# Second attention of a four-layer gated network: row normalisation on another engine, scatters by a table, shorter routing steps

## The chip, the cores and the metric

One core of one Trainium2 chip. The metric is device time of one execution in microseconds (us), median of several runs; lower is better. Five engines work side by side, each through its own list of instructions, and wait for each other by semaphores: TensorE (PE), VectorE (DVE), ScalarE (ACT), GpSimd (POOL) and SyncE (SP, which issues DMAs).

## What is computed

64 sequences of 64 tokens with 128 features pass four layers, each a cross attention with 16 heads and a feed-forward net, both added to x through a tanh gate:

```python
x = x + tanh(g_xattn[1]) * _L1_xattn_ref(ctx, layernorm(x), ctx, mask, ...)   # causal attention, x gives the keys
x = x + tanh(g_ffn[1])   * _L1_ffn_ref(layernorm(x), router_w, router_b, w1, w2, w3)
```

The change lies in the second layer. Its attention normalises each row of x, and its feed-forward net is a mixture of 8 experts: every token picks the two experts with the highest router score, takes the next free place in each (a running count over all tokens, up to a capacity), and a token whose place is over the capacity keeps its own row in place of the expert's:

```python
scores = x_flat @ router_w + router_b
top_scores, assign = top_k(scores, 2)
onehot = one_hot(assign, 8)                          # token, choice, expert
pos = cumsum(cumsum(onehot, axis=0), axis=1)         # place within the expert
mask = onehot * (pos < cap)                          # cap = 1024
grouped = ...                                        # rows of x by expert and place
h = gelu((grouped @ w2) * (grouped @ w1));  eo = h @ w3
out = where(kept, eo[e_id, p_id], x) weighted by softmax(top_scores)
```

## The kernel before

The 4096 tokens are 32 tiles of 128 rows; x stays in SBUF (`x_sb`). An attention stage runs as a software pipeline, `attention_order`: in half t every engine works on several tiles at once, in an order written out by hand. In half t TensorE makes the scores of tile t, VectorE their maximum (L1976) and the difference to it (L1982, two parts), TensorE transposes that (L777), ScalarE takes the exponent one half later (L1084), TensorE multiplies with the values (L735), and the output is added to x in half t+3 (VectorE L1636). Tile t+3's rows are normalised in half t into `xn` (two buffers), which TensorE transposes in the half after (L672).

In the second attention (`attention(1)`, halves 0 to 34) the same halves carry the start of the mixture, so that it needn't wait for the end of the stage. After the residual of tile t-3, VectorE takes its mean and variance (L1936, L1945, L1954), GpSimd the power -0.5 of the variance (`rstd`, L1240), and in the next half VectorE writes the normalised row into `xn_all` (L1699, `normalise_routed`) before it turns to the maximum of its own half. TensorE makes router logits of it. Batches of 8, 8, 6, 5 and 5 tiles are then routed in four steps by VectorE, each at the end of a half ahead of the maximum: the first choice, the second, places (`place`, from counts that TensorE sums), and rows (`find_rows`). The steps for batches 0 to 2 fall in halves 13 to 16, 21 to 24 and 27 to 30, those of batches 3 and 4 around and behind the end of the loop. GpSimd then writes each token's row to its two places in a buffer in memory, an indirect DMA of 128 rows each (`scatter`, L1264): 64 in all, two per tile.

GpSimd's half in the loop: the scatter of choice 0 (after VectorE's differences of the half before), `xn` (L1407), the scatter of choice 1, the bias added to x (L1428), `rstd`. Two scatters stand in each of halves 17 to 34, and 28 behind the loop. SyncE waits for all 64 before it loads the experts' rows (`sm<-slots`); GpSimd multiplies them (L1474), TensorE transposes them (L803) and multiplies them with the weights (L812). Behind the loop VectorE adds the tokens over capacity to x, a loop over 32 tiles (L2034).

## Time and profile before

| what | value |
|---|---|
| median of 3 runs | 1075.32 us (1074.9 to 1075.91) |
| profiled execution, its own time | 1080.05 us |
| its span in the trace | 1078.2 us |
| granted TensorE clock, mean | 0.901 |
| busy share of the span | PE 83%, DVE 81%, ACT 63%, POOL 54% |
| second attention with what belongs to it | about 228 to 390 us of the span |
| scatters behind the loop | 395 to 431 us |

The shares are averages over stages with different limits, so they are read by stretches of the span and then by single halves. A row of the view in order of time gives the start, the duration, the engine, the line and the operation, what is written and read, and in brackets the idle time ahead of it and what ended it. "issue" there is time in which the engine waited for nothing that the profile shows.

### The profile page before, as it was taken

The numbers are of one execution on the slowest core, as the hardware profiler recorded it, in microseconds if no ns is written. First come the engines' busy times: TensorE is split into PE (matmuls) and PEld (weight loads), VectorE is DVE, ScalarE is ACT, GpSimd is POOL, SyncE is SP. The second block draws the span as 40 slices with busy tenths as digits, with TensorE's granted clock in tenths as the row PEclk, the third lists the DMA queues.
The fourth block names the chain that finished last, engine by engine and source line by source line (L and its number), as shares of the span: only waits on it lengthen the run. The fifth ranks groups of instructions, "written<-read, shape, count | busy, mean of one in ns | idle before, by whom it ended". The sixth has DMA issues, their size and how long they took to land.

```text
span 1078.2 us, 30008 instructions
## 1 busy us (share of the span) xinstructions
PE 899.7 (83%) x11463; PEld 696.7 (65%) x11481; DVE 877.8 (81%) x2299; ACT 678.5 (63%) x1740; POOL 579.9 (54%) x691
## 2 busy tenths in 40 slices
PE   8999999999999952699959999978889999634453
PEld 5888879988887741466538787854447777412232
DVE  5989987878899972556658888869978999799997
ACT  5878864367776720245437777768867888644553
POOL 6444402253357677222088877425563688667744
PEclk9999999999999976699979999989999999755555
DMA  8760000000000011465311111000000000000000
GB/s 219 180 245 2 3 2 2 2 2 2 3 17 27 27 40 50 121 178 165 94 36 32 31 26 32 13 1 2 2 2 2 2 3 2 2 5 16 15 21 25
DMA packets 60527, 44.43 MB, mean 41 GB/s; under 512 B 15196, under 2 KB 55781, under 8 KB 59366
## 3 DMA queue, kind: packets, MB, share of 16 engines
q1 hardware_dynamic: 55718, 34.09, 10.8%
q0 software_dynamic: 4096, 8.34, 2.7%
q8 instruction: 90, 1.47, 0.6%
q14 instruction: 47, 0.39, 0.1%
q10 hardware_dynamic: 576, 0.13, 0.1%
HBM read 23.73 MB, written 18.87 MB: 40 GB/s over the span
## 4 chain that ended last, share of the span: by engine, by line
PE 59%; DVE 23%; issue 6%; POOL 4%; ACT 3%; DVEq 2%; DMA 1%; POOLq 0%; another core or an unknown queue 0%; SPq 0%; ACTq 0%
PE ps L777 10%; PE ps L735 9%; PE ps L708 6%; PE ps L618 4%; PE ps L749 4%; DVE rowmax L1976 3%; PE ps L528 3%; PE ps L812 3%; PE ps L821 3%; PE ps L813 3%; PE ps L672 2%; DVE sm L1982 2%; PE ps L688 2%; PE ps L628 2%; DVE big L1848 2%
## 5 line engine op out<-in xcount | busy, mean ns | idle before, releaser
L1976 DVE TENSOR_REDUCE rowmax<-ps 128x16 f32<-128x1024 f32 x128 | 155.6, 1216 | 29.2 <-PE ps L708 27.9
L1084 ACT ACTIVATE pr<-ps 128x512 f32<-128x512 f32 x256 | 139.0, 595 | 58.8 <-PE ps L777 56.0
L1982 DVE TENSOR_TENSOR sm<-ps,rowmax 128x512 f32<-128x512 f32 x256 | 165.0, 686 | 3.4
L777 PE MATMUL ps<-cst,sm 128*128 128x128 f32 x1024 | 143.4, 280 | 16.0 <-DVE sm L1982 12.5
L735 PE MATMUL ps<-vbd,pr 128*64 128x18 f32 x4096 | 142.0, 212 | 1.6 <-issue 1.0
L735 PEld LDWEIGHTS ps<-vbd,pr 128*64 128x64 f32 x4096 | 134.2, 138 | 6.3 <-ACT pr L1084 1.6
L777 PEld LDWEIGHTS ps<-cst,sm 128*128 128x128 f32 x1024 | 111.5, 141 | 36.5 <-issue 24.8
L1407 POOL TENSOR_SCALAR xn<-x_sb,mv_all,rstd_all 128x128 f32<-128x128 f32 x122 | 98.8, 810 | 36.6 <-PE ps L672 29.2
L963 ACT ACTIVATE qbd<-ps,bqp,cst 128x128 f32<-128x128 f32 x256 | 104.8, 464 | 6.2 <-PE ps L688 2.4
L1248 POOL DMA_INDIRECT big<-expert_out,row_g x64 | 68.5, 1070 | 48.7 <-DMA expert_out<-xn_all 22.8
L1264 POOL DMA_INDIRECT slots<-xn_all,row_s x64 | 65.0, 1015 | 35.8 <-DVE sm L1982 17.0
L1240 POOL TENSOR_TENSOR rstd_all<-mv_all,cst 128x1 f32<-128x1 f32 x64 | 36.1, 567 | 77.9 <-DVE mv_all L1954 37.7
L908 PE MATMUL ps<-wT,xqT_both 128*128 128x512 bf16 x56 | 26.7, 628 | 57.9 <-ACT xqT_both L1049 55.9
L1254 POOL TENSOR_TENSOR rstd_all<-mv_all,cst 128x1 f32<-128x1 f32 x60 | 34.6, 577 | 63.7 <-DVE mv_all L1948 53.1
L1021 ACT ACTIVATE vbd<-ps 64x128 f32<-64x128 f32 x192 | 53.4, 278 | 23.0 <-PE ps L528 15.8
L1098 ACT ACTIVATE oT<-ps 128x128 f32<-128x128 f32 x128 | 35.5, 277 | 48.0 <-PE ps L681 45.7
L1278 POOL TENSOR_TENSOR q_out<-q_r,q_s 128x1280 bf16<-128x1280 f32 (+2 forms) x18 | 37.9, 2107 | 49.7 <-DVE q_r L1781 43.3
L1636 DVE SCALAR_TENSOR_TENSOR x_sb<-ps,tg,x_sb 128x128 f32<-128x128 f32 x192 | 54.7, 290 | 10.4 <-PE ps L886 7.6
L749 PE MATMUL ps<-wo,oT 128*128 128x128 f32 x256 | 61.6, 323 | 1.4 <-ACT oT L1098 1.4
L528 PE MATMUL ps<-wv,ctxT 128*64 128x64 f32 x1024 | 53.7, 235 | 3.8 <-ACT big L976 3.8
L1474 POOL TENSOR_TENSOR hid<-sm 128x512 f32<-128x512 f32 x16 | 23.1, 1445 | 62.5 <-DMA sm<-slots 62.5
L1915 DVE RECIPROCAL rden<-ps 128x16 f32<-128x16 f32 x128 | 32.5, 254 | 25.8 <-PE ps L749 10.2
(314 smaller groups left out, 2347.9 us busy)
## 6 DMA issues: line engine op xcount, KB each, us to landing
slots<-hT SPq DMA_DIRECT2D x8, 1024.0 KB, 12.0
sm<-slots SPq DMA_DIRECT2D x32, 256.0 KB, 3.2
expert_out<-xn_all SPq DMA_DIRECT2D x16, 256.0 KB, 2.9
ew<-in_L_ffn_w SPq DMA_DIRECT2D x24, 128.0 KB, 2.6
out<-x_sb SPq DMA_DIRECT2D x32, 64.0 KB, 1.5
slots<-xn_all,row_s POOLq DMA_INDIRECT x64
big<-expert_out,row_g POOLq DMA_INDIRECT x64
x_sb<-in_x SPq DMA_DIRECT2D x1, 512.0 KB, 4.5
```

The source lines that it names most:

```text
L528: last = nc.tensor.matmul(dst[a * S:(a + 1) * S, b * S:(b + 1) * S].rearrange("p (r w) -> p r w", r=RG), ctxT[:, t * P + b * S:t * P + (b ...
L708: last = nc.tensor.matmul(bank(0, r)[:, b * P:(b + 1) * P], qbd[x][rows, b * S:(b + 1) * S, :].rearrange("d q h -> d (q h)"), keys[rows, : ...
L735: last = nc.tensor.matmul(dst[:, :, h2, :], probs[:, h2, :], heads[:, :, h2, :], start=True, stop=True, skip_group_check=True)
L749: last = nc.tensor.matmul(mixed[:, M_Y], oT[x][:, :], wo[l][:, :], start=True, stop=(l != 2))
L777: last = nc.tensor.transpose(turned[b][:, r * P:(r + 1) * P], sm[x][:, c:c + P], ident)
L963: last = nc.scalar.activation(qbd[y][:, :, a], src[:, P:2 * P], ACT.Identity, scale=parity[:, a:a + 1], bias=bqp[l][:, a:a + 1])
L1084: nc.scalar.activation(pr[y][:, b, :], turned[b], ACT.Exp, scale=SCALE).then_inc(p_ready[y], 1)
L1248: nc.gpsimd.indirect_dma_start(got[i % 2][s][:, k, :], None, eo_d, bass.IndirectOffsetOnAxis(ap=row_g[:, k, t:t + 1].bitcast(U32), axis=0) ...
L1264: nc.gpsimd.indirect_dma_start(slots_d[c], bass.IndirectOffsetOnAxis(ap=row_s[:, c, u:u + 1].bitcast(U32), axis=0), xn_all[:, u * D:(u + 1 ...
L1407: nc.gpsimd.tensor_scalar(xn[buf][:, :], xt, mv_all[:, 2 * u:2 * u + 1], rstd_all[:, u:u + 1], ALU.subtract, ALU.mult).then_inc(xn_ready[b ...
L1976: v.tensor_reduce(row3, sc, AX.X, ALU.max).then_inc(rowmax_ready[x], 1)
L1982: v.tensor_tensor(sm[x][:, :].rearrange("p (r g k) -> p r g k", r=RG, k=S)[:, part], sc[:, part], row3[:, part].unsqueeze(3).broadcast_to( ...
```

## The change

1. **Normalisation.** In `attention(1)` the rows of tile t+3 are normalised by ScalarE, at the end of its half, with one activation (scale rstd, bias minus mean times rstd). The bias comes from 32 new small operations of GpSimd in the feed-forward net before (`mean_in`). GpSimd's addition of y_bias waits for ScalarE's activation now, as it overwrites its input, and `rstd` stands behind that addition, ahead of the second scatter.
2. **Scatters by a table.** `scatter_plan` gives each half two scatters while fewer than two batches are ready and three after that: 2 in each of halves 17 to 24, 3 in 25 to 29, 1 in 30, 3 in 31 to 34. 44 stand in the loop and 20 behind it.
3. **Routing steps of VectorE.** `oh` gets a third plane, the sum of both choices (one operation more in the second choice); `take_routed` multiplies where it copied; `place` has three operations in place of five, `find_rows` five in place of seven.

```diff
+    def scatter_plan():
+        waiting = [(b, u, c) for b, (first, end) in enumerate(BATCHES) for u in range(first, end) for c in range(2)]
+        plan = {}
+        for t in range(T + 3):
+            ready = sum(batch_at(t - n, 4) is not None for n in range(t + 1))
+            plan[t] = [waiting.pop(0) for _ in range(2 if ready < 2 else 3) if waiting and waiting[0][0] < ready]
+        return plan, waiting
...
                     if t >= 0:
                         project_ahead()
+                    if l == 1 and further is not None:
+                        u = further * NS + y
+                        act.wait_ge(mean_ready, u + 1)
+                        if ahead is not None:
+                            act.wait_ge(xnT_psum[y], IT * k + ahead + 1)
+                        nc.scalar.activation(xn[y][:, :], x_sb[:, u * D:(u + 1) * D], ACT.Identity, scale=rstd_all[:, u:u + 1], bias=mean_in[:, u:u + 1]
+                                             ).then_inc(xn_ready[y], 1)
...
-                    if l == 1 and scattered(t) is not None:
+                    if l == 1 and plan[t]:
                         if prev is not None:
                             pool.wait_ge(sm_ready[y], subtracted(l, prev))
-                        scatter(*scattered(t), 0)
+                        scatter(*plan[t][0])
...
+                    if rows is not None and l == 1:
+                        pool.wait_ge(xn_ready[buf], IT * k + rows + 1)
+                        nc.gpsimd.tensor_tensor(xt, xt, y_bias_b[l][:, :], ALU.add).then_inc(x_biased[buf], 1)
+                    elif rows is not None:
...
+                    if oldest is not None and l == 1:
+                        rstd(k, oldest, y)
+                    if l == 1 and plan[t][1:]:
                         if new is not None:
                             pool.wait_ge(s_psum[x], IT * l + new + 1)
-                        scatter(*scattered(t), 1)
+                        for one in plan[t][1:]:
+                            scatter(*one)
...
-                    if oldest is not None and l == 1:
-                        rstd(k, oldest, y)
...
                     if older is not None:
                         rstd(k, older, x)
+                        t = NS * older + x
+                        pool.wait_ge(rstd_ready[x], IT * k + older + 1)
+                        nc.gpsimd.tensor_scalar(mean_in[:, t:t + 1], mv_all[:, 2 * t:2 * t + 1], rstd_all[:, t:t + 1], -1.0, ALU.mult, ALU.mult
+                                                ).then_inc(mean_ready, 1)
...
-                    v.tensor_copy(pre[:, :, 0:n // 2], mixed[:, M_SIDE][:, 0:n].rearrange("p (k n) -> p k n", k=2)).then_inc(count_taken, 1)
+                    v.tensor_tensor(pre[:, :, 0:n], mixed[:, M_SIDE][:, 0:2 * n].rearrange("p (k n) -> p k n", k=2), oh[:, 0:2, first * E:end * E],
+                                    ALU.mult).then_inc(count_taken, 1)
...
+                if c == 1:
+                    dve.wait_ge(oh_ready, 3 * b + 2)
+                    v.tensor_tensor(oh[:, 2, cols], oh[:, 0, cols], oh[:, 1, cols], ALU.add).then_inc(oh_ready, 1)
...
                 dve.wait_ge(count_taken, b + 1)
-                link(v.tensor_tensor(pre[:, 1, 0:n], pre[:, 1, 0:n], pre[:, 0, 0:n], ALU.add))
-                v.tensor_reduce(batch_sum[:, :, :], oh[:, :, cols].rearrange("p k (t e) -> p k e t", e=E), AX.X, ALU.add)
-                link(v.tensor_tensor(pre[:, :, 0:n], pre[:, :, 0:n], oh[:, :, cols], ALU.mult))
+                link(v.tensor_reduce(pos[:, :, first:end], pre[:, :, 0:n].rearrange("p k (t e) -> p k t e", e=E), AX.X, ALU.add))
+                link(v.tensor_reduce(batch_sum[:, :, :], oh[:, 0:3:2, cols].rearrange("p k (t e) -> p k e t", e=E), AX.X, ALU.add))
...
-                v.tensor_scalar(row_f[:, :, tiles], r_k[:, :, tiles], -float(CAP), float(E * CAP), ALU.mult, ALU.add)
-                link(v.tensor_scalar(valid[:, :, tiles], pos[:, :, tiles], float(CAP), None, ALU.is_lt))
-                link(v.tensor_tensor(pos[:, :, tiles], pos[:, :, tiles], valid[:, :, tiles], ALU.mult))
-                link(v.tensor_tensor(row_f[:, :, tiles], row_f[:, :, tiles], pos[:, :, tiles], ALU.add))
-                v.tensor_copy(row_g[:, :, tiles], row_f[:, :, tiles])
-                link(v.tensor_scalar(pos[:, :, tiles], valid[:, :, tiles], -float(4 * SLOTS), float(4 * SLOTS), ALU.mult, ALU.add))
-                v.tensor_tensor(row_s[:, :, tiles], row_f[:, :, tiles], pos[:, :, tiles], ALU.add).then_inc(rows_placed, 1)
+                v.tensor_scalar(valid[:, :, tiles], pos[:, :, tiles], float(CAP), float(4 * SLOTS), ALU.is_ge, ALU.mult)
+                link(v.scalar_tensor_tensor(row_f[:, :, tiles], pos[:, :, tiles], float(CAP), pos[:, :, tiles], ALU.is_lt, ALU.mult))
+                link(v.scalar_tensor_tensor(row_f[:, :, tiles], r_k[:, :, tiles], -float(CAP), row_f[:, :, tiles], ALU.mult, ALU.add))
+                v.tensor_scalar(row_g[:, :, tiles], row_f[:, :, tiles], float(E * CAP), None, ALU.add)
+                v.scalar_tensor_tensor(row_s[:, :, tiles], row_f[:, :, tiles], float(E * CAP), valid[:, :, tiles], ALU.add, ALU.add).then_inc(rows_placed, 1)
```

GpSimd's list in one half of the loop, before (half 24; L1264 scatters, L1407 normalises, L1428 adds the bias, L1240 is rstd):

```order
L1264 DMA slots0<-xn_all,row_s 8192x128
L1407 TENSOR_SCALAR xn1<-x_sb,mv_all,rstd_all 128x128
L1264 DMA slots1<-xn_all,row_s 8192x128
L1428 TENSOR_TENSOR x_sb<-x_sb,y_bias_b1 128x128
L1240 TENSOR_TENSOR rstd_all<-mv_all,cst 128x1
```

The same list in the changed kernel, half 26, with three scatters (L1281 scatters, L1410 adds the bias, L1257 is rstd):

```order
L1281 DMA slots1<-xn_all,row_s 8192x128
L1410 TENSOR_TENSOR x_sb<-x_sb,y_bias_b1 128x128
L1257 TENSOR_TENSOR rstd_all<-mv_all,cst 128x1
L1281 DMA slots0<-xn_all,row_s 8192x128
L1281 DMA slots1<-xn_all,row_s 8192x128
```

The normalisation is gone from the list, the bias addition and rstd stand right behind the first scatter, and two scatters follow them.

ScalarE's list in the changed kernel, one half of the second attention from the exponent (L1094) on:

```order
L1094 ACTIVATE pr0<-ps 128x512 x2
L1108 ACTIVATE oT1<-ps 128x128
L1110 ACTIVATE xnT1<-ps 128x128
L965 ACTIVATE xrT0<-ps 128x128
L1031 ACTIVATE vbd1<-ps 64x8x2x8 x2
L973 ACTIVATE qbd0<-ps,bqp1,cst 128x128 x2
L978 ACTIVATE q_r<-ps,bkp1,odd_pair 128x128 x2
L1128 ACTIVATE xn0<-x_sb,mean_in,rstd_all 128x128
```

The last row is new; the seven ahead of it are those of the half before the change, in the same order.

## Rows read from the trace of the kernel before

**Rows 1.** Stretches: engine's busy us (instructions), granted clock, DMA share, GB/s.
```profile
250.00:290.00 40.00, 40.00 (x680) 34.65 (x680) 34.56 (x95) 31.57 (x94) 15.79 (x26) 1.00 0.01 2
306.00:331.00 25.00, 24.74 (x400) 20.81 (x399) 23.08 (x61) 19.68 (x59) 19.49 (x25) 1.00 0.09 29
...
397.00:432.00 35.00, 7.75 (x33) 3.67 (x34) 10.67 (x47) 1.99 (x4) 25.97 (x27) 0.60 0.15 49
```

**Rows 2.** Order of time: start, us, engine, line, operation [idle before <-releaser]; half 12 to 13.
```profile
283.10 1.23 DVE L1976 TENSOR_REDUCE rowmax<-ps 128x16 f32<-128x1024 f32 x1 [0.31 <-PE ps L708]
...
288.65 1.21 DVE L1976 TENSOR_REDUCE rowmax<-ps 128x16 f32<-128x1024 f32 x1
```

**Rows 3.** Order of time, GpSimd from the start of half 32.
```profile
385.90 1.03 POOL L1264 DMA_INDIRECT slots<-xn_all,row_s  x1 [1.02 <-DVE sm L1982]
...
388.22 0.59 POOL L1240 TENSOR_TENSOR rstd_all<-mv_all,cst 128x1 f32<-128x1 f32 x1
388.99 1.03 POOL L1264 DMA_INDIRECT slots<-xn_all,row_s  x1 [0.18 <-issue]
```

**Rows 4.** By line, GpSimd, 395.1 to 431: busy us, mean ns | idle before.
```profile
L1264 POOL DMA_INDIRECT slots<-xn_all,row_s x28 | 27.5, 981 | 8.4 <-issue 8.4
```

**Rows 5.** Order of time, from the last scatter to the first expert.
```profile
436.64 1.36 POOL L1474 TENSOR_TENSOR hid<-sm 128x512 f32<-128x512 f32 x1 [5.74 <-DMA sm<-slots]
...
434.75 7.90 DVE L2034 SCALAR_TENSOR_TENSOR x_sb<-xn_all,wx,x_sb  x20 [5.25 <-issue]
...
442.14 1.19 PE L812 MATMUL ps<-q_r,ew 128*128 128x512 f32 x1 [1.36 <-DVEq L2090]
```

**Rows 6.** Order of time, VectorE, end of finding rows for batch 3.
```profile
396.95 0.17 DVE L1736 TENSOR_TENSOR row_s<-row_f,pos 128x10 int32<-128x10 f32 x1
```

**Rows 7.** Order of time, VectorE, placing and finding rows of batch 0.
```profile
298.13 0.22 DVE L1719 TENSOR_TENSOR pre<-pre 128x64 f32<-128x64 f32 x1
298.38 0.39 DVE L1720 TENSOR_REDUCE batch_sum<-oh 128x16 f32<-128x128 bf16 x1
...
299.54 1.22 DVE L1976 TENSOR_REDUCE rowmax<-ps 128x16 f32<-128x1024 f32 x1
...
303.48 0.17 DVE L1730 TENSOR_SCALAR row_f<-r_k 128x16 f32<-128x16 f32 x1
...
304.55 1.22 DVE L1976 TENSOR_REDUCE rowmax<-ps 128x16 f32<-128x1024 f32 x1
```

**Rows 8.** Order of time, the turn from half 10 to half 11.
```profile
276.23 0.81 ACT L968 ACTIVATE q_m<-ps,bkp,odd_pair 128x128 f32<-128x128 f32 x2
...
277.65 0.16 DVE L1954 TENSOR_TENSOR mv_all<-mv,cst 128x2 f32<-128x2 f32 x1
277.73 0.34 DVE L1699 TENSOR_SCALAR xn_all<-x_sb,mv_all,rstd_all 128x128 f32<-128x128 f32 x1
277.89 0.60 POOL L1240 TENSOR_TENSOR rstd_all<-mv_all,cst 128x1 f32<-128x1 f32 x1 [2.64 <-DVE mv_all L1954]
...
278.24 0.33 PE L672 MATMUL ps<-cst,xn 128*128 128x128 f32 x1
...
278.38 1.23 DVE L1976 TENSOR_REDUCE rowmax<-ps 128x16 f32<-128x1024 f32 x1 [0.31 <-PE ps L708]
```

**Rows 9.** ScalarE's line L988: ns min/median/max, first and last start.
```profile
L988 ACT ACTIVATE hT<-x_sb,mean_in,rstd_all x32: 478/499/505, 706.7 to 780.6; 128x128 f32<-128x128 f32 x32
```

**Rows 10.** Order of time, subtraction and transposes of half 11.
```profile
280.24 0.68 DVE L1982 TENSOR_TENSOR sm<-ps,rowmax 128x512 f32<-128x512 f32 x1
...
281.02 1.04 PE L777 MATMUL ps<-cst,sm 128*128 128x128 f32 x8
```

**Rows 11.** Order of time, GpSimd near the end of the first FFN.
```profile
220.21 0.55 POOL L1240 TENSOR_TENSOR rstd_all<-mv_all,cst 128x1 f32<-128x1 f32 x1 [1.57 <-DVE mv_all L1648]
```

**Rows 12.** Order of time, a scatter and VectorE's L1699 in half 19.
```profile
317.53 1.03 POOL L1264 DMA_INDIRECT slots<-xn_all,row_s  x1 [0.50 <-issue]
...
317.87 0.92 DVE L1699 TENSOR_SCALAR xn_all<-x_sb,mv_all,rstd_all 128x128 f32<-128x128 f32 x1
```

More of the change, by code:

```diff
@@ L1266, in scatter @@
                     xn_all[:, u * D:(u + 1) * D], None, bounds_check=SLOTS - 1, oob_is_err=False).then_inc(sent, 16)
[L1268 to L1274 removed]
+            plan, left = scatter_plan()
             def over_blocks(dst, src, factor, width, op):
```

40 lines of the change are left out of this document (15 added, 25 removed).

## The prediction

> **What bounds the kernel now.** I read the stage of the second attention first by stretches, then by single halves in order of time, and last the passage from its end to the first expert. In the plain halves TensorE is busy for all of 40.00 us and VectorE for 34.56, ScalarE for 31.57, GpSimd for 15.79 [rows 1]: TensorE sets the pace, one half in 4.73 us. From the stretch at 306 on GpSimd carries two scatters in each half as well and reaches 19.49 of 25 us, still not full [rows 1]. In the halves that hold a step of the routing VectorE sets the pace instead, without idle time between its operations [rows 2]. Between 397 and 432 everything stands except GpSimd, busy for 25.97 of 35 us by 27 instructions, with TensorE at 7.75 [rows 1]: these are the scatters that did not fit into the loop. So two places matter: how long a half is, and how many scatters are left at the end.
>
> **The scatters left at the end.** The first scatter of half 32 starts at 385.90, after a wait for VectorE's subtraction; from there GpSimd has work without a break [rows 3]: halves 32 to 34 hold two scatters and one rstd each, and then 28 scatters follow, which take 27.5 us and 8.4 us of gaps [rows 4], 1.28 us each. That is 34 scatters. By the new table 44 are issued inside the loop instead of 36: 16 in halves 17 to 24, three in each of 25 to 29, one in half 30, three in 31 to 34. So from half 32 on 9 + 20 = 29 remain. Five fewer at 1.28 us are **-6.4 us**. Fewer do not come off, since three of the eight extra ones stand in halves 32 to 34 themselves, where GpSimd is already the bound. What follows the last scatter hangs on it alone: the load of the slots and GpSimd's hid at 436.64 after 5.74 us of waiting for it [rows 5]; I move this block as a whole.
>
> One thing inside the block need not move along. VectorE's loop over 32 residual rows (L2034) does its last 20 operations only from 434.75 on, after 5.25 us in which nothing shown held it, and the first expert's L812 waits 1.36 us for VectorE's queue [rows 5]. If that slow stretch ends with the scatters, as it does here, the loop moves along, perhaps with one round of two operations more to do (0.7 us). If it vanishes, 1.36 us more are won. The tail's bounds are -5.7 and -7.8; I take -6.4, the value of a block that moves whole.
>
> GpSimd must not run dry. It comes to the left-over scatters at 385.90 + 9 x 1.28 + 3 rstd of 0.78 (0.59 and a gap of 0.18) [rows 3], about 399.8; the rows of the batch that it then needs are written at 396.95 [rows 6], and the table moves rstd(31) behind one scatter more, some 1.3 us. That is still in time: 0.
>
> **VectorE's shorter steps.** Placing a batch takes from 298.13 to 299.54, 1.41 us, and finding its rows from 303.48 to 304.55, 1.07 us [rows 7]. Placing goes from five operations to three; each that goes is worth about the 0.25 us between the first two rows of [rows 7], with its wait: -0.55. Finding goes from seven to five, and two waits go too: two of seven of 1.07 us and the waits, -0.4. The second choice gains one operation with its wait: +0.2, a little under the same 0.25. In the loop this happens for three batches. A half cannot fall below TensorE's 4.73 us: the half of finding rows lasts 5.01 us (299.54 to 304.55 [rows 7]), so of its 0.4 at most 0.28 count there. I take -1.65 for placing, -0.9 for finding, +0.6 for choosing: -1.95.
>
> **The normalisation moved to ScalarE.** It leaves GpSimd (0.80 us of work that was not on the path) and stands at the end of ScalarE's half, after the second L968, at about 276.92 [rows 8]. ScalarE does the same operation, 128x128 from SBUF with a scale and a bias per row, in 499 ns elsewhere [rows 9]; it has room, as it is busy for 31.57 of 40 us [rows 1], and TensorE's L672 takes the rows at 278.24, 0.8 us after they would be ready at 277.42 [rows 8]. What costs is the new chain behind it. GpSimd now adds the bias after the normalised rows are there, and rstd stands behind the bias; VectorE's L1699 of the next half waits for that rstd. At the end of half 10 that is 277.42, then 0.08 us to pass on as between L1954 (277.81) and L1240 (277.89) [rows 8], bias 0.42, rstd 0.60, so rstd is ready at about 278.5 and L1699 starts at 278.6 in place of 277.73 [rows 8]. The maximum (L1976) then starts near 278.85 in place of 278.38, and the subtraction ends near 281.4 in place of 280.92 [rows 8, 10]. TensorE takes the second half of that tile in the middle of L777, at 281.02 + 0.52 = 281.54 [rows 10]. So the slip of 0.47 us fits into a plain half, with only 0.1 us to spare; I count 0 for the 16 or so plain halves, between 0 and +0.25 each. In the three halves with the first choice, which follow a plain half and are VectorE's (283.10 to 288.65 is 5.55 us, no idle time [rows 2]), L1699's slip counts: about 0.6 each, **+1.75**. In the other routing halves ScalarE is done early, because the half before was long: 0.
>
> GpSimd's extra 32 small operations (mean times rstd) lie in the first FFN, where it waits 1.57 us before each rstd [rows 11]; with 0.33 to 0.6 us each they stay inside: 0.
>
> **The sum.** -6.4 - 1.95 + 1.75 = -6.6. The profiled execution took 1080.05 us by its own time (span 1078.2), so 1073.4 for its like; it was 0.4% over the median of the runs, 1075.32, and I take the difference as it is: 1075.3 - 6.6 = **1068.7 us**.
>
> **The rivals.** *The lock on VectorE's port.* In the loop before, L1699 lasts 0.92 us instead of 0.34 when a scatter has begun ahead of it: the scatter of 1.03 us starts at 317.53, L1699 at 317.87, and it ends 0.23 us after the scatter [rows 12]. There it has room, since its rstd is long ready. In the changed kernel L1699 is released by rstd, and the next thing on GpSimd behind rstd is a scatter, which starts 0.18 us after rstd's end when nothing holds it [rows 3], against about 0.08 us for VectorE. So VectorE should come first and the scatter wait. If the scatter comes first instead, L1699 ends 0.18 + 1.03 + 0.23 = 1.44 us after rstd in place of 0.42, 1.0 us later, and that breaks the 0.1 us of room in each of the halves 18 to 29. Eight of them lose about 1.0, four that follow a long half about 0.8: +11, and the sum is +4.4, so 1079.7, slower than before. It decides as soon as more than seven of those halves lose the race. The Trainium skill's page "SBUF — State Buffer", section "Who interferes with whom", says that whoever issues first holds the port pair shared by these two engines for its whole instruction and the other blocks fully; 0.92 against 0.34 us agrees. By that rule the outcome hangs on those 0.1 us. I give it 15%.
>
> *No room in the plain halves.* If ScalarE's operation or the hand-overs take 0.2 us more than I have put, each of some 16 plain halves loses 0.15 to 0.3: +2.5 to +4.5, and three scatters, bias and rstd sum to 3 x 1.3 + 0.42 + 0.78 = 5.1 us, over 4.73, so that the halves 25 and 26 can lose 0.3 more. The time is 1071 to 1074. 14%.
>
> *VectorE's loop stays.* If L2034 still ends at 442 with its slow stretch unmoved, the expert waits for it and the scatters' gain is hidden: only the loop's -0.2 remains, 1075. Its slow stretch began before the scatters were done and ended 4 us after them, which speaks for their moving together. 8%.
>
> *More than forecast.* The slow stretch vanishes and the choice halves lose nothing: -7.8 - 1.95 = -9.7, 1065.6. 10%.
>
> *The table does not help.* If the three-scatter halves push GpSimd late enough that half 32 starts with scatters owed, the five come back at 1.28 each. GpSimd has halves 29 to 31 without a bias to catch up, 3 x 1.3 + 0.78 = 4.7 us in halves of 4.73 and more. 3%, near 1073.
>
> **How the numbers follow.** The forecast has 50% (1066.5 to 1071.5). What this kernel's runs can tell from no change is about 0.2%, 2.2 us, so faster means under 1073.2 and slower over 1077.5. Faster: 50 + 10 + 10 of the plain halves' 14 + 2 = 72%. Same: 4 + 8 + 1 + 1 of the lock's 15 = 14%. Slower: 14%. Both ends of the unknown costs and the hidden gain lie between 1065 and 1076; the lock beyond that is left out with the upper part of its 15%.
>
> **What would show it.** Right: 22 scatters behind the last rstd, the hid near 430; L1699 starting about 0.85 us later against L1954 than before, with 0.34 us each; TensorE still full in the plain halves. Wrong: L1699 at 0.9 to 1.1 us directly behind rstd in halves 18 to 29; a gap ahead of L777 in each plain half; L812 waiting several us for VectorE's queue; idle GpSimd between 386 and the last scatter.

## The result: 0.74% slower, and the profile after

The changed kernel takes 1083.81 us (median of 10 runs) against 1076.3 us for the kernel before beside it: a ratio of 1.0074, 95% interval 1.0055 to 1.0092, or +8.0 us by the ratio (the two medians lie 7.5 us apart). The forecast was 1068.7 us, 6.6 us faster. The profiled execution has a span of 1083.7 us.

By stretches (columns as in [rows 1]: length, then PE, PEld, DVE, ACT, POOL busy, granted clock, DMA share, GB/s):

```profile
250.00:290.00 40.00, 39.18 (x643) 33.71 (x643) 34.68 (x98) 33.79 (x101) 8.33 (x18) 1.00 0.01 2
306.00:331.00 25.00, 24.16 (x395) 20.88 (x392) 21.39 (x62) 20.02 (x60) 15.27 (x22) 0.97 0.08 26
345.00:395.00 50.00, 44.46 (x580) 35.97 (x579) 33.38 (x105) 28.29 (x84) 27.22 (x34) 0.83 0.09 28
```

The first two stretches answer to [rows 1]: TensorE is still nearly full, and GpSimd has less to do. The loss is in the third, which before, where the stage begins 2.7 us later in the span, reads:

```profile
345.00:395.00 50.00, 43.81 (x671) 35.59 (x667) 44.35 (x149) 29.30 (x87) 34.17 (x43) 0.94 0.09 30
```

TensorE is busy for as long, but with 580 matmuls in place of 671, and its granted clock is 0.83 in place of 0.94. Between the starts of two neighbouring maxima (L1976 before, L1995 after) a half can be measured: the plain halves 6 to 11 have 4.72 to 4.73 us in both kernels, but the halves 25 to 29, those with three scatters, sum to 35.95 us after and 26.70 before; one of them, half 29, takes 10.27 in place of 5.19.

Here is what happens there, first from the end of half 25 into half 26 (order of time; rows of four engines):

```profile
354.75 0.45 POOL L1410 TENSOR_TENSOR x_sb<-x_sb,y_bias_b 128x128 f32<-128x128 f32 x1 [3.12 <-ACT xn L1128]
355.16 0.57 POOL L1257 TENSOR_TENSOR rstd_all<-mv_all,cst 128x1 f32<-128x1 f32 x1
...
355.76 0.35 DVE L1719 TENSOR_SCALAR xn_all<-x_sb,mv_all,rstd_all 128x128 f32<-128x128 f32 x1 [1.21 <-POOL rstd_all L1257]
...
355.92 1.10 POOL L1281 DMA_INDIRECT slots<-xn_all,row_s  x1 [0.20 <-issue]
...
357.32 0.98 POOL L1281 DMA_INDIRECT slots<-xn_all,row_s  x1 [0.30 <-issue]
...
357.79 0.47 PE L759 MATMUL ps<-wo,oT 128*128 128x128 f32 x2
...
358.61 0.97 POOL L1281 DMA_INDIRECT slots<-xn_all,row_s  x1 [0.30 <-issue]
...
360.49 0.26 DVE L1934 RECIPROCAL rden<-ps 128x16 f32<-128x16 f32 x1 [1.92 <-remote]
360.55 1.09 ACT L1094 ACTIVATE pr<-ps 128x512 f32<-128x512 f32 x2 [1.34 <-PE ps L787]
```

GpSimd stands idle for 3.12 us until ScalarE's normalised rows (L1128) are there, then does its bias and rstd, and then has three scatters to do one right behind the other. VectorE's reciprocal (L1934) waits for TensorE, whose matmuls up to L759 have their end at 358.26 by the records; it starts at 360.49. ScalarE's exponent is late in the same way. ("Remote" ends a wait where the profile finds no operation whose recorded end fits the signal that came.) Later it gets worse (half 29, TensorE and VectorE in order of time; then the halves 26, 27, 29 and 30 as stretches):

```profile
376.80 0.99 PE L745 MATMUL ps<-vbd,pr 128*64 128x18 f32 x23
378.26 0.31 PE L745 MATMUL ps<-vbd,pr 128*64 128x18 f32 x4 [0.47 <-issue]
379.02 0.31 PE L745 MATMUL ps<-vbd,pr 128*64 128x18 f32 x4 [0.45 <-issue]
379.79 0.21 PE L745 MATMUL ps<-vbd,pr 128*64 128x18 f32 x1 [0.46 <-issue]
...
384.42 0.26 DVE L1934 RECIPROCAL rden<-ps 128x16 f32<-128x16 f32 x1 [5.58 <-remote]
```
```profile
356.00:363.00 7.00, 6.41 (x108) 5.23 (x108) 4.84 (x17) 4.12 (x12) 5.90 (x7) 1.00 0.13 41
363.00:370.50 7.50, 5.93 (x57) 4.67 (x54) 5.39 (x19) 4.50 (x15) 3.33 (x6) 0.78 0.06 20
376.30:386.60 10.30, 8.55 (x81) 6.48 (x79) 4.55 (x18) 4.20 (x13) 6.33 (x8) 0.72 0.13 40
386.60:393.60 7.00, 7.00 (x74) 5.95 (x74) 3.99 (x12) 3.14 (x8) 1.63 (x2) 0.50 0.03 9
```

TensorE's own matmuls come four at a time with gaps of 0.45 to 0.47 us in which nothing shown holds it, and behind such halves its granted clock falls from 1.00 (2.4 GHz) to 0.50 (1.2 GHz): half 30, 7.04 us long, does the same work as half 30 before in 4.74 us.

The end of the stage answers to [rows 3 to 5]:

```profile
385.84 0.60 POOL L1257 TENSOR_TENSOR rstd_all<-mv_all,cst 128x1 f32<-128x1 f32 x1 [2.38 <-DVE mv_all L1973]
389.92 1.03 POOL L1281 DMA_INDIRECT slots<-xn_all,row_s  x1 [3.48 <-DVE sm L2001]
...
394.38 1.03 POOL L1281 DMA_INDIRECT slots<-xn_all,row_s  x1 [2.20 <-PE ps L718]
...
396.99 0.98 POOL L1281 DMA_INDIRECT slots<-xn_all,row_s  x1 [0.30 <-issue]
400.40 0.60 POOL L1257 TENSOR_TENSOR rstd_all<-mv_all,cst 128x1 f32<-128x1 f32 x1 [2.43 <-DVE mv_all L1973]
...
436.74 0.97 POOL L1281 DMA_INDIRECT slots<-xn_all,row_s  x1 [0.30 <-issue]
...
441.24 5.23 DVE L2052 SCALAR_TENSOR_TENSOR x_sb<-xn_all,wx,x_sb  x10 [5.25 <-issue]
443.25 1.26 POOL L1492 TENSOR_TENSOR hid<-sm 128x512 f32<-128x512 f32 x1 [5.54 <-DMA sm<-slots]
```

From the start of half 31 to the end of the last scatter it is 44.10 us in place of 48.35, so 4.25 us are won there: 29 scatters stand from half 32 on, as counted ahead, not 34. GpSimd has four long waits between 382 and 401, 10.5 us in all, where before it had work without a break from the first scatter of half 32 on (385.90). Behind that scatter, here at 396.99, one of the four remains, 2.43 us. VectorE's loop (L2052) leaves its slow stretch 3.5 us after the last scatter's end (3.9 before): it moved along.

### The profile page after: what moved, and what is told of

The parts are those of the page before. It is cut to its first block, busy times and chain, and to the rows that moved or that the text cites. A ratio compares the mean times of both kernels' runs of the same rounds, so it can differ in the third digit from the quotient of the medians.

```text
span 1083.7 us, 30021 instructions
## 1 busy us (share of the span) xinstructions
PE 907.7 (84%) x11463; PEld 703.2 (65%) x11481; DVE 872.2 (80%) x2284; ACT 687.4 (63%) x1769; POOL 561.4 (52%) x694
## 4 chain that ended last, share of the span: by engine, by line
PE 57%; DVE 19%; issue 8%; POOL 7%; ACT 5%; DVEq 2%; DMA 1%; another core or an unknown queue 0%; POOLq 0%; SPq 0%; ACTq 0%
PE ps L787 10%; PE ps L745 8%; PE ps L718 6%; PE ps L628 4%; PE ps L759 3%; PE ps L538 3%; PE ps L831 3%; DVE rowmax L1995 3%; PE ps L822 3%; PE ps L823 3%; PE ps L682 2%; PE ps L698 2%; PE ps L638 2%; POOL q_out L1289 2%; DVE big L1867 2%
## 5 line engine op out<-in xcount | busy, mean ns | idle before, releaser
L1995 DVE TENSOR_REDUCE rowmax<-ps 128x16 f32<-128x1024 f32 x128 | 155.4, 1214 | 27.4 <-PE ps L718 26.8
L1094 ACT ACTIVATE pr<-ps 128x512 f32<-128x512 f32 x256 | 138.9, 597 | 57.1 <-PE ps L787 49.9
L787 PE MATMUL ps<-cst,sm 128*128 128x128 f32 x1024 | 144.1, 281 | 13.5 <-DVE sm L2001 9.5
L745 PE MATMUL ps<-vbd,pr 128*64 128x18 f32 x4096 | 144.5, 212 | 3.8 <-issue 3.4
L745 PEld LDWEIGHTS ps<-vbd,pr 128*64 128x64 f32 x4096 | 136.0, 139 | 9.2 <-issue 4.1
L787 PEld LDWEIGHTS ps<-cst,sm 128*128 128x128 f32 x1024 | 113.2, 142 | 31.9 <-issue 21.8
L1422 POOL TENSOR_SCALAR xn<-x_sb,mv_all,rstd_all 128x128 f32<-128x128 f32 x93 | 74.7, 804 | 26.4 <-PE ps L682 20.0
L1281 POOL DMA_INDIRECT slots<-xn_all,row_s x64 | 64.1, 1002 | 22.7 <-issue 16.7
L1271 POOL TENSOR_TENSOR rstd_all<-mv_all,cst 128x1 f32<-128x1 f32 x60 | 34.5, 575 | 62.0 <-DVE mv_all L1967 51.1
L759 PE MATMUL ps<-wo,oT 128*128 128x128 f32 x256 | 62.5, 326 | 1.5 <-ACT oT L1108 1.5
L1934 DVE RECIPROCAL rden<-ps 128x16 f32<-128x16 f32 x128 | 32.5, 254 | 35.8 <-remote 13.3
L1410 POOL TENSOR_TENSOR x_sb<-x_sb,y_bias_b 128x128 f32<-128x128 f32 x29 | 13.2, 455 | 89.5 <-ACT xn L1128 89.5
```

The lines of the kernel that those rows point to most:

```text
L745: last = nc.tensor.matmul(dst[:, :, h2, :], probs[:, h2, :], heads[:, :, h2, :], start=True, stop=True, skip_group_check=True)
L759: last = nc.tensor.matmul(mixed[:, M_Y], oT[x][:, :], wo[l][:, :], start=True, stop=(l != 2))
L787: last = nc.tensor.transpose(turned[b][:, r * P:(r + 1) * P], sm[x][:, c:c + P], ident)
L1094: nc.scalar.activation(pr[y][:, b, :], turned[b], ACT.Exp, scale=SCALE).then_inc(p_ready[y], 1)
L1281: nc.gpsimd.indirect_dma_start(slots_d[c], bass.IndirectOffsetOnAxis(ap=row_s[:, c, u:u + 1].bitcast(U32), axis=0), xn_all[:, u * D:(u + 1 ...
L1422: nc.gpsimd.tensor_scalar(xn[buf][:, :], xt, mv_all[:, 2 * u:2 * u + 1], rstd_all[:, u:u + 1], ALU.subtract, ALU.mult).then_inc(xn_ready[b ...
```

## The experiments

Two theories stand for the lengthened halves. **Late**: ScalarE's operation at the end of its half is too late, and bias, rstd and everything behind them slip. **Row**: scatters of GpSimd one right behind the other hold up TensorE. The table shows the runs that bear on them (four more stand at the end), the time with its ratio to the kernel before in the same batch, then, from one profiled execution of each, the sum of the halves 25 to 29 and the block from the first maximum of the stage to the end of the last scatter. "Slot" is ScalarE's normalisation directly behind its two exponents in place of the end of its half; in "order", which is that of a half with all its scatters, S is a scatter, n the normalisation on GpSimd, b the bias, r rstd. The next half begins with an S again, so "S b r S S" has three scatters in a row, "S r S b S" two, "S n S b r" none beside another.

| kernel | normalised by | order of GpSimd | us | ratio, 95% | halves 25–29 | block |
|---|---|---|---|---|---|---|
| before | GpSimd | S n S b r | 1075.1–1076.4 | 1 | 26.70 | 202.9 |
| after | ScalarE, end | S b r S S | 1083.81 | 1.0074 [1.0055, 1.0092] | 35.95 | 212.4 |
| e4_route_only | GpSimd | S n S b r | 1073.76 | 0.9985 [0.9974, 0.9995] | 26.28 | 200.6 |
| e1_two | ScalarE, end | S b r S | 1077.59 | 1.0016 [1.0006, 1.0026] | 27.57 | 205.8 |
| e3_rstd | ScalarE, end | S r b S S | 1081.13 | 1.0065 [1.004, 1.009] | 34.40 | 206.8 |
| g1_after_spread | ScalarE, end | S r S b S | 1074.51 | 0.9996 [0.9982, 1.0009] | 31.34 | 200.4 |
| e2_three_pool | GpSimd | S n S S b r | 1069.4 | 0.9943 [0.9927, 0.996] | 28.16 | 198.4 |
| e5_row | GpSimd | S S S r n b | 1081.73 | 1.005 [1.0033, 1.0067] | 31.28 | 206.5 |
| f1_slot_two | ScalarE, slot | S b r S | 1075.35 | 0.9993 [0.998, 1.0005] | 25.65 | 201.5 |
| f2_slot_three | ScalarE, slot | S b r S S | 1077.8 | 1.0014 [1.0001, 1.0026] | 31.13 | 201.5 |
| f3_slot_spread | ScalarE, slot | S r S b S | 1070.29 | 0.9946 [0.993, 0.9963] | 27.11 | 197.2 |
| h1_filler | ScalarE, slot | S b r S + 3 additions | 1073.78 | 0.9988 [0.9978, 0.9998] | 25.30 | 202.5 |
| k4_null | ScalarE, slot | S b r S + empty scatter | 1084.62 | 1.0079 [1.0058, 1.0099] | 34.92 | 210.6 |
| k3_after_filler | ScalarE, end | S b r S + 3 additions | 1080.05 | 1.0047 [1.003, 1.0064] | 27.35 | 205.7 |

### The parts of the change one by one

**e4_route_only**: the changed kernel with the normalisation back on GpSimd in the old order and two scatters in a half, so that only VectorE's shorter steps are left.

> The shorter routing steps of VectorE alone: the normalisation on GpSimd in the old order, two scatters per half. Both theories: faster than the kernel before by 1 to 2.5 us, as the halves with place and find_rows shrink and nothing else moves: 1073.5 to 1075.5 us.

1073.76 us, -1.6 us by its ratio; the block is 2.3 us shorter. The steps of the routing gain about what was forecast (-1.95).

**e1_two**: ScalarE normalises, but no half has three scatters.

```diff
-            plan[t] = [waiting.pop(0) for _ in range(2 if ready < 2 else 3) if waiting and waiting[0][0] < ready]
+            plan[t] = [waiting.pop(0) for _ in range(2) if waiting and waiting[0][0] < ready]
```

> The changed kernel with at most two scatters in each half again (36 in the loop, 28 behind it); the normalisation on ScalarE and the shorter routing steps stay. Theory A (three scatters in a half hold up TensorE's instructions in halves 25 to 30, and its clock falls): the loss is gone, halves 25 to 30 take 4.7 to 5.7 us as before, TensorE's clock stays at 1.00 until the end of the loop, 1074 to 1077 us. Theory B (the chain ScalarE, bias, rstd, L1719 makes the halves longer): at least half of the loss stays, 1080 us or more.

1077.59 us: 0.31% or 3.3 us more by the ratios than e4_route_only, to which it adds ScalarE's normalisation. So the move costs some 3 us already without a third scatter, and the third scatters cost 6.2 us more in place of gaining 6.4.

**e2_three_pool**: three scatters, with the normalisation on GpSimd.

```diff
-                    if rows is not None and l == 1:
-                        pool.wait_ge(xn_ready[buf], IT * k + rows + 1)
-                        nc.gpsimd.tensor_tensor(xt, xt, y_bias_b[l][:, :], ALU.add).then_inc(x_biased[buf], 1)
-                    elif rows is not None:
+                    if rows is not None:
...
-                    if oldest is not None and l == 1:
-                        rstd(k, oldest, y)
                     if l == 1 and plan[t][1:]:
...
+                    if oldest is not None and l == 1:
+                        rstd(k, oldest, y)
```

> The changed kernel with the normalisation back on GpSimd, in the old order of its half (scatter, normalisation, further scatters, bias, rstd); three scatters per half by the table and the shorter routing steps stay. Theory A (three scatters in a half are the cause): TensorE still stalls in halves 25 to 30, 1081 us or more, since the scatters stand as close as in the changed kernel. Theory B (the chain through ScalarE is the cause): the loss is gone and the table's five scatters are won, 1068 to 1071 us.

1069.4 us, 0.57% faster than before: the table and the routing steps together do what was forecast for the whole. GpSimd has more to do here than in the changed kernel, but does not wait for ScalarE, and in the loop no three scatters follow each other while there are rows to normalise.

**e3_rstd**: rstd ahead of the bias, so that it does not wait for ScalarE.

```diff
+                    if oldest is not None and l == 1:
+                        rstd(k, oldest, y)
                     if rows is not None and l == 1:
                         pool.wait_ge(xn_ready[buf], IT * k + rows + 1)
...
-                    if oldest is not None and l == 1:
-                        rstd(k, oldest, y)
```

> The changed kernel with rstd moved ahead of the bias addition on GpSimd, so that it no longer stands behind ScalarE's normalisation; all else stays. Theory A (three scatters): as slow as the changed kernel, 1081 to 1086 us. Theory B (the chain): L1719 starts as early as in the kernel before, and most of the loss is gone, 1076 us or less.

1081.13 us, and the halves 25 to 29 still sum to 34.40: a late rstd is not what makes them long. The theory "late" falls for these halves, as far as it means rstd.

### Where ScalarE normalises, and in which order the scatters stand

**f1_slot_two** moves the activation behind the two exponents, with two scatters:

```diff
+                    if l == 1 and further is not None:
+                        u = further * NS + y
+                        act.wait_ge(mean_ready, u + 1)
...
                     if t >= 0:
                         project_ahead()
-                    if l == 1 and further is not None:
```

> The changed kernel with ScalarE's normalisation moved from the end of its half to a place behind the two exponents, where ScalarE waits for TensorE anyway, and two scatters per half. If what the normalisation cost (156.0 against 152.1 us for the 31 halves, with it and without it at two scatters) is its place at the end of ScalarE's half, with bias and rstd behind it, the halves come back to 152 to 153 us: 1073 to 1075 us. If it is ScalarE's extra work itself, the time stays at 1077 to 1078.

1075.35 us, 0.9993 against 1.0016 for e1_two, and 151.75 us from maximum 0 to 31 in place of 156.0: in that slot, where ScalarE otherwise waits, the operation is free. At the end of the half it is not.

**f2_slot_three** and **f3_slot_spread** add the third scatter, once in the order of the changed kernel, once with rstd and bias between the scatters (the edit of f3_slot_spread on GpSimd):

```diff
                         scatter(*plan[t][0])
+                    if oldest is not None and l == 1:
+                        rstd(k, oldest, y)
+                    if l == 1 and plan[t][1:]:
+                        if new is not None:
+                            pool.wait_ge(s_psum[x], IT * l + new + 1)
+                        scatter(*plan[t][1])
...
-                    if oldest is not None and l == 1:
-                        rstd(k, oldest, y)
-                    if l == 1 and plan[t][1:]:
-                        if new is not None:
-                            pool.wait_ge(s_psum[x], IT * l + new + 1)
-                        for one in plan[t][1:]:
+                    if l == 1:
+                        for one in plan[t][2:]:
                             scatter(*one)
```

> The changed kernel with ScalarE's normalisation behind the two exponents; three scatters per half by the table, GpSimd's order as in the changed kernel (scatter, bias, rstd, scatter, scatter). Theory B2 (GpSimd stands and waits for ScalarE's late normalisation in the middle of its half, and is late from then on): the wait is gone, 1067 to 1071 us. Theory A2 (three scatters in a row, the last two of a half and the first of the next, hold up TensorE's instructions): they still stand in a row when GpSimd has no idle time, TensorE stalls in halves 25 to 30, 1075 us or more.

> As the run with the normalisation behind the exponents and three scatters, but GpSimd's order is scatter, rstd, scatter, bias, scatter, so that at most two scatters stand in a row. Theory A2: no stalls of TensorE, 1066 to 1070 us, faster than the order with three in a row by 5 us or more. Theory B2: the same time as that order within 1.5 us.

1077.8 and 1070.29 us: the same operations on every engine, 0.7% apart by their order on GpSimd alone. In f2_slot_three, without a wait for ScalarE, half 25 (GpSimd, TensorE's L759 and who waits for it):

```profile
346.10 1.03 POOL L1281 DMA_INDIRECT slots<-xn_all,row_s  x1 [0.20 <-issue]
...
346.94 0.47 PE L759 MATMUL ps<-wo,oT 128*128 128x128 f32 x2
...
347.44 0.97 POOL L1281 DMA_INDIRECT slots<-xn_all,row_s  x1 [0.30 <-issue]
348.71 0.97 POOL L1281 DMA_INDIRECT slots<-xn_all,row_s  x1 [0.30 <-issue]
350.42 0.26 DVE L1934 RECIPROCAL rden<-ps 128x16 f32<-128x16 f32 x1 [2.81 <-remote]
350.49 1.09 ACT L1094 ACTIVATE pr<-ps 128x512 f32<-128x512 f32 x2 [2.51 <-remote]
```

The same half in f3_slot_spread:

```profile
344.84 1.03 POOL L1281 DMA_INDIRECT slots<-xn_all,row_s  x1 [0.58 <-issue]
345.91 0.47 POOL L1416 TENSOR_TENSOR x_sb<-x_sb,y_bias_b 128x128 f32<-128x128 f32 x1
...
345.97 0.47 PE L759 MATMUL ps<-wo,oT 128*128 128x128 f32 x2
...
346.53 0.25 DVE L1936 RECIPROCAL rden<-ps 128x16 f32<-128x16 f32 x1
346.54 0.99 POOL L1281 DMA_INDIRECT slots<-xn_all,row_s  x1 [0.17 <-issue]
```

With the three in a row VectorE's reciprocal starts 3.0 us after the end of L759 (347.41 to 350.42); with the bias between them, 0.1 us after it.

**g1_after_spread** is the changed kernel in that order, its normalisation left at the end of ScalarE's half (the same edit as above).

> The changed kernel as it is, with ScalarE's normalisation at the end of its half, but GpSimd's order in a half is scatter, rstd, scatter, bias, scatter in place of scatter, bias, rstd, scatter, scatter. Theory A2: most of the loss goes, 1070 to 1074 us. If the wait for ScalarE's late normalisation costs by itself as well, the halves stay long, 1077 us or more.

1074.51 us, 0.9996: of the 8.0 us that the change lost the order takes back 8.4. But it is 5.4 us behind f3_slot_spread, which differs in ScalarE's place alone. Its halves 26 and 29 still have 7.20 and 7.59 us; in half 29, where no bias is left to stand between, three scatters are in a row again (in f3_slot_spread too, where that half takes only 5.34). Half 26 has no such excuse: there "late" has a part that the runs don't explain.

**e5_row** puts all scatters of a half in a row at its start, with the normalisation on GpSimd; rstd stands behind them.

```diff
-                        scatter(*plan[t][0])
+                        for one in plan[t]:
+                            scatter(*one)
+                    if oldest is not None and l == 1:
+                        rstd(k, oldest, y)
```

> The kernel with the normalisation on GpSimd and three scatters per half (1069.4 us), in another order: all scatters of a half in a row, then rstd, normalisation, bias. No wait for ScalarE here. Theory A2 (three in a row hold up TensorE): TensorE's instructions stall in halves 25 to 34 and the halves lengthen by 4 us or more in all, 1073 us or more. Theory B2: within 1.5 us of 1069.4.

1081.73 us, 1.1% behind e2_three_pool by the ratios. It fits "row", but does not decide: rstd and the normalisation are later too, and already the halves 17 to 19, with two scatters, have 5.44 us.

### What it is in the third scatter

**h1_filler** is f1_slot_two with three additions of GpSimd in the third scatter's place, whose results nothing reads:

```diff
+                        if t >= 25 and t != 30:
+                            for n in range(3):
+                                f = 3 * [25, 26, 27, 28, 29, 31, 32, 33, 34].index(t) + n
+                                nc.gpsimd.tensor_tensor(filler[:, f * D:(f + 1) * D], y_bias_b[l][:, :], y_bias_b[l][:, :], ALU.add)
```

> The changed kernel with the normalisation behind ScalarE's exponents and two scatters per half; in the halves that held a third scatter GpSimd does three additions of 128x128 into a scratch tile in its place, about 1.3 us, whose results nobody reads. Theory A2 (scatters in a row hold up TensorE): no TensorE result comes late, the 31 halves take 152 to 153 us as with two scatters, 1074 to 1076.5 us. Theory C (GpSimd is merely full and hands rstd and bias over late): the halves 25 to 30 lengthen as with three scatters in a row, 156 to 158 us for the 31 halves, 1079 us or more.

**k4_null** is f1_slot_two with a third scatter into a table that nothing reads, whose bound lets no row but row 0 through:

```diff
+                        if 25 <= t < 30:
+                            b, u, c = plan[t][-1]
+                            nc.gpsimd.indirect_dma_start(
+                                spare_d, bass.IndirectOffsetOnAxis(ap=row_s[:, c, u:u + 1].bitcast(U32), axis=0),
+                                xn_all[:, u * D:(u + 1) * D], None, bounds_check=0, oob_is_err=False).then_inc(sent, 16)
```

> The variant with ScalarE's normalisation behind its exponents and two scatters in a half (1075.35 us), with a third scatter in a row in the halves 25 to 29 that goes to a table of its own that nothing reads and whose bound lets no row but row 0 through. Theory that the instruction itself, or its descriptors, is what holds TensorE back when three stand in a row: the halves 25 and 29 grow to about 6.9 and 7.4 as with three real ones, the stage by about 5 us, 1079 to 1081. Rival, that it is the rows that are written: the halves stay at 4.7 to 5.7 and the time at 1075 to 1076.

1073.78 and 1084.62 us, the second 3.6 us over the most that the theory allowed. GpSimd in half 25, h1_filler first:

```profile
347.30 1.03 POOL L1282 DMA_INDIRECT slots<-xn_all,row_s  x1 [0.19 <-issue]
348.37 1.11 POOL L1444 TENSOR_TENSOR filler<-y_bias_b 128x128 bf16<-128x128 f32 x3
349.65 0.99 POOL L1282 DMA_INDIRECT slots<-xn_all,row_s  x1 [0.17 <-issue]
```

k4_null, with TensorE and who waits for it:

```profile
345.98 1.03 POOL L1282 DMA_INDIRECT slots<-xn_all,row_s  x1 [0.19 <-issue]
...
346.83 0.47 PE L760 MATMUL ps<-wo,oT 128*128 128x128 f32 x2
...
347.32 0.97 POOL L1443 DMA_INDIRECT spare<-xn_all,row_s  x1 [0.30 <-issue]
...
348.60 0.97 POOL L1282 DMA_INDIRECT slots<-xn_all,row_s  x1 [0.31 <-issue]
349.66 0.26 DVE L1940 RECIPROCAL rden<-ps 128x16 f32<-128x16 f32 x1 [2.18 <-remote]
```

GpSimd is as long at work (1.11 us of additions, 0.97 us of empty scatter), at the same place, and the one costs nothing (25.30 us in the halves 25 to 29, f1_slot_two 25.65) while the other costs 9.3 us (34.92). So it is neither GpSimd's time nor the rows written: five indirect DMA instructions, each put right behind another, cost 9 us in these halves. In this half VectorE goes on 0.09 us after the third scatter's end, at 349.57, although L760 had ended at 347.30.

**k3_after_filler** makes the same trade in the changed kernel itself (additions in halves 25 to 29, two scatters everywhere).

> The changed kernel with two scatters in a half, and in the halves 25 to 29 three additions of 128x128 in the third scatter's place, whose results nothing reads. Theory that it is the third scatter itself: the halves 25 to 29 stay as in the variant with two scatters (1077.6 us), within 0.3 us each, and the time is 1077 to 1079. Rival, that it is GpSimd's late time behind the wait for ScalarE, whatever stands there: those halves grow as in the changed kernel (5.4 to 10.3 us), the stage by about 10 us, and the time is 1084 or more, as the tail keeps its five scatters.

In the profiled execution the halves 25 to 29 sum to 27.35 us, as in e1_two (27.57), so here too it takes the scatter. But the median, 1080.05 us, is over the 1079 that this theory allowed, and 3.3 us behind e1_two by the ratios. The profiles (block 205.7 and 205.8) don't show where that lies: the one is of this kernel's fastest execution, 1078.46 us, the other of e1_two's slowest, 1079.38 us. So here the additions are not shown to cost nothing.

What a scatter does shows in something else that the trace holds: the moment at which a signal arrives that an engine sends at the end of a group of operations. In the plain halves 5 to 11 of the kernel before none of TensorE's 77 signals comes over 0.1 us after the recorded end of its matmul. From the first scatter to the last maximum 80 of 144 do, among them all 33 whose matmul ends while a scatter runs; none arrives while one runs, and half of the late ones come within 0.40 us after its end. ScalarE's signals keep their time (0 of 85 late in the halves 17 to 30). So a single scatter already holds TensorE's signals; in a row the next one starts after 0.30 us. The rule is less strict there: in the changed kernel 45 of 153 arrive while a scatter runs.

In half 25 of f2_slot_three the signals of L745, L597 and L759 and both of L787 come between 349.63 and 350.51, 2.2 to 3.0 us after the recorded ends. The last two lie 0.04 us apart, though the eight matmuls of L787 take 1.08 us, so these at least were done before, and only their signals were held. That this is what makes a row dear is a reading of the traces, with no run of its own. A row does not always cost as much: beside the rows of three in halves 26 and 27 of f2_slot_three the reciprocal starts 0.44 and 0.54 us after the end of L759, and beside a row of two in half 28 of e2_three_pool 1.78 us.

### Behind the loop

Four runs look for more around f3_slot_spread and e2_three_pool. **g2_unroll** is f3_slot_spread with VectorE's loop over 32 residual rows written out, and rstd behind the second scatter in the halves without a bias; **g3_clock** adds this edit of TensorE's matmuls that only hold its clock, which **k1_pool_clock** makes in e2_three_pool and **k2_slot_clock** in f3_slot_spread:

```diff
-            pe.wait_ge(pool_prep, SCATTERS_LATE)
-            keep_clock(26)
+            pe.wait_ge(sent, 16 * 2 * T)
+            keep_clock(22)
```

> The run with the normalisation behind the exponents and the spread order (1070.3 us), with two edits: in halves without a bias rstd stands behind the second scatter (GpSimd waited 2.24 us there), and VectorE's loop over 32 residual rows behind the stage is written out as 32 instructions without a loop. Expected: 1 us less from the last maximum to the last scatter, the residual rows done before the scatters end and no wait of the first expert for VectorE, 1 to 2 us: 1067 to 1068.5 us. If the slow stretch of that loop is not due to its being a loop, 1069 to 1070.

> The same with TensorE's 26 clock-keeping matmuls moved: 22 of them, behind the wait for all scatters in place of some 20 us ahead of it, so that the granted clock is at its higher level when the first expert starts. Expected: clock 1.00 from the first transposes on, where it was 0.50 for some 9 us, and 1.5 to 3 us less than without this edit, 1064.5 to 1067 us; if loads and the other engines set the pace of the first expert, no change.

> The variant with GpSimd's normalisation and three scatters in a half (1069.4 us) with 22 matmuls that only hold the clock, released when the last scatter is done, in place of 26 that are released some scatters earlier. Theory: the first expert's first steps then run at the full granted clock, as in the variant with the loop written out, where this was worth 1.6 us (1071.94 to 1070.34): about 1067.8 us. Rival: there the expert began late for other reasons and the matmuls filled time that this variant does not have; then 1069.4 or a little more, since 22 matmuls at 0.31 us (6.85 us) stand ahead of the first expert's own.

> The same 22 matmuls in the variant with ScalarE's normalisation behind its exponents and the scatters spread (1070.29 us). Theory: 1.6 us less, 1068.7. Rival: no change, 1070.3.

g2_unroll takes 1071.94 us (0.9965 [0.9953, 0.9978]), no better than f3_slot_spread. Its loop does come early, but a scatter beside it lasts 7.04 us in place of 0.97 (VectorE and GpSimd in order of time):

```profile
401.57 8.49 DVE L2056 SCALAR_TENSOR_TENSOR x_sb<-xn_all,wx,x_sb 128x128 f32<-128x128 f32 x32
...
403.86 7.04 POOL L1281 DMA_INDIRECT slots<-xn_all,row_s  x1 [0.30 <-issue]
411.21 0.97 POOL L1281 DMA_INDIRECT slots<-xn_all,row_s  x1 [0.30 <-issue]
```

g3_clock takes 1070.34 us (0.9955 [0.9941, 0.997]): with the clock at 1.00 from 432 on, 1.6 us less by the medians, which the two intervals do not separate. k1_pool_clock takes 1072.04 us (0.9964 [0.9949, 0.9978]) and k2_slot_clock 1070.14 us (0.9942 [0.9921, 0.9962]) against 0.9943 and 0.9946 without the edit: nothing gained, as the rival said, and in k1_pool_clock perhaps something lost. In its profile the block is 3.9 us longer than in e2_three_pool, through code that is the same in both; so that much lies between two executions of one and the same stage. The fastest versions remain e2_three_pool, f3_slot_spread and k2_slot_clock, 0.54 to 0.58% faster than before and 1.3% faster than the change; among them the intervals decide nothing.

## Why the prediction was wrong, step by step

The sign was wrong and the time 15.1 us too low.

- **The scatters left at the end, -6.4.** The count was right (29 for 34) and the block did move whole, with VectorE's loop behind it. It gained 4.25 us in the changed kernel and 4.5 in e2_three_pool, less than the lower bound of 5.7. "GpSimd must not run dry: 0" failed: behind the first scatter of half 32 it waits 2.43 us in the changed kernel, for VectorE's variance, and in e2_three_pool 1.90 us for the rows of batch 3, ahead of its first left-over scatters. That is the missing 2 us.
- **VectorE's shorter steps, -1.95.** Placing takes 0.81 us in place of 1.41 and finding 0.66 in place of 1.07, 0.6 and 0.4 less as worked out. e4_route_only measures -1.6. That a half cannot fall below 4.73 us was wrong in a detail: half 15 has 4.59 us there.
- **The normalisation moved, +1.75.** The chain was right where it was worked out. In a plain half after the change:

```profile
275.19 0.46 POOL L1410 TENSOR_TENSOR x_sb<-x_sb,y_bias_b 128x128 f32<-128x128 f32 x1 [3.76 <-ACT xn L1128]
275.35 0.31 DVE L1973 TENSOR_TENSOR mv_all<-mv,cst 128x2 f32<-128x2 f32 x1
275.61 0.55 POOL L1257 TENSOR_TENSOR rstd_all<-mv_all,cst 128x1 f32<-128x1 f32 x1
276.19 0.35 DVE L1719 TENSOR_SCALAR xn_all<-x_sb,mv_all,rstd_all 128x128 f32<-128x128 f32 x1 [0.53 <-POOL rstd_all L1257]
```

  L1719 starts 0.84 us after L1973 does, in place of 0.08 [rows 8]: 0.76 us later, where 0.85 was forecast, and the plain halves keep 4.73 us. But e1_two against e4_route_only measures +3.3 us, not +1.75: the halves 3, 5 and 12 have 0.55, 0.24 and 0.35 us more, and beside the scatters the halves 24, 26 and 29 lose as well (5.89, 6.14 and 5.28 us for 4.68, 5.64 and 4.77). With three scatters the same place costs 5.4 us (g1_after_spread against f3_slot_spread).
- **GpSimd's small operations: 0.** Right: 0.26 us each, behind a wait of 1.21 us.
- **The lock on VectorE's port** (15%) did not come. In half 26 above L1719 starts 0.03 us after rstd, takes 0.35 us, and the scatter follows 0.16 us behind its start: VectorE wins the race as argued from [rows 3, 12].
- **No room in the plain halves** (14%) and **VectorE's loop stays** (8%) did not come either. Of the signs listed for wrong one showed, idle GpSimd behind 386, but as a consequence.
- **The step that failed** is that three scatters in a half are so much time of GpSimd, "3 x 1.3 + 0.42 + 0.78 = 5.1 us", to be set against 4.73 and absorbed but for 0.3 us in two halves. Both the forecast and that rival priced a scatter by its time alone. What the runs show in its place: an indirect DMA holds back TensorE's signals, and three in a row delay what waits for them by up to 3.5 us (half 29 of the changed kernel), whether they write rows or not; in the halves 25 to 29 as long a stretch of additions does not. The change makes this row itself: its scatters all wait behind bias and rstd, which wait for ScalarE. With rstd and bias between the scatters and ScalarE's operation in its idle slot, the forecast's gain of 6 us is there (f3_slot_spread, -5.8 us). From f3_slot_spread to the changed kernel it is +5.4 us for ScalarE's place and +8.4 us for the row, and so +8.0 us against before. Part of that is the clock's: behind the stalls TensorE runs at 0.50, as in half 30.

The trace of before could have warned of it. In its halves 17 to 31 no two scatters stand side by side, and VectorE is mostly still at work when the held signals come, up to 0.8 us late. But in half 32 two do stand in a row, from 385.90 to 388.21, and there is this row:

```profile
388.96 0.26 DVE L1915 RECIPROCAL rden<-ps 128x16 f32<-128x16 f32 x1 [1.35 <-PE ps L749]
```

The signals of four groups of TensorE all come between 388.84 and 388.96 there, the first of them, L735's, 0.94 us after the recorded end. No row had the price of three in a row beside TensorE's work, and the forecast gave none for it.

What stays open is why a scatter holds these signals, and whether the gaps of 0.45 us between groups of four of TensorE's matmuls follow from it. The ends of matmuls are modelled in the records, so it is not shown either that no matmul came late as well.

## What to carry to other kernels

Indirect DMAs on GpSimd beside a full TensorE should be spread with other operations between them; three in a row made a half up to 2.7 us longer here (f2_slot_three against f1_slot_two), a filler of equal time in the same place did not (h1_filler). An operation moved to an engine with spare time belongs into that engine's idle slot, not at its end: the busy share says that there is room, the order of time where. And an engine that is made to wait for another bunches up what stands behind the wait, so that what was harmless when spread must be priced again as a row.

## What the runs showed of the hardware

- While GpSimd runs an indirect DMA of 128 rows (0.97 to 1.1 us), TensorE's signals are held: in the kernel before 80 of 144 come over 0.1 us late in the stage with scatters and none arrives while one runs; in the plain halves 0 of 77 are late. Three in a row delay what waits for TensorE by 2 to 3.5 us in the worst halves and by 0.5 us in others; with an empty one as the third the five halves take 34.92 us in place of 25.65.
- In g2_unroll 32 scalar_tensor_tensor operations of VectorE with two inputs from SBUF hold one scatter for 7.04 us. The Trainium skill's page "SBUF — State Buffer", section "Who interferes with whom", says that such an instruction contends with a GpSimd instruction that reads SBUF, and that whoever issues first holds the pair for its whole instruction. The trace agrees that GpSimd is held, but for the rest of the row of 32 (to 410.06), not for one instruction of 0.35 us; the scatter ahead of it, at 402.51 beside the same row, took only 1.05 us.
- VectorE's loop in hardware gets to its last 9 to 20 operations only 3.5 to 3.9 us after the last scatter, in both kernels, with waits of up to 5.27 us ahead of single operations that nothing shown explains; written out (g2_unroll), the 32 run without a gap from 401.57 on.
